# Two PSUM copies moved from ScalarE to VectorE in a pipelined attention and MLP block

**Profiler page.** The page is one execution under the profiler, slowest core; times in us unless marked ns, Lnnn a source line. Parts: engine busy times, 40 slices in busy tenths (PEclk is TensorE's granted clock), DMA queues, the critical chain, the costliest instruction groups (busy, mean ns, idle before and its releaser), DMA issues.

```text
span 2183.8 us, 47206 instructions
## 1 busy us (share of the span) xinstructions
PE 2040.6 (93%) x20438; PEld 846.7 (39%) x20438; DVE 1828.7 (84%) x2349; ACT 2012.7 (92%) x1428; POOL 1954.9 (90%) x600
## 2 busy tenths in 40 slices
PE   5667779999999999999999999999999999999887
PEld 1112224343434434343444434344443434344453
DVE  6787888988989898998989899898989989898521
ACT  5999999999999999999999999999999999999311
POOL 7999999999999999999999999999999999999000
PEclk9998999999999999999999999999999999999999
DMA  5001514252331515243241514225151522415250
GB/s 184 1 25 30 112 26 93 50 93 64 57 85 35 95 43 105 52 72 70 44 89 40 107 49 83 69 36 110 25 99 50 90 67 52 86 30 99 58 98 10
DMA packets 561359, 146.32 MB, mean 67 GB/s; under 512 B 531072, under 2 KB 548608, under 8 KB 560640
## 3 DMA queue, kind: packets, MB, share of 16 engines
q1 hardware_dynamic: 561152, 143.30, 32.4%
HBM read 88.15 MB, written 46.73 MB: 62 GB/s over the span
## 4 chain that ended last, share of the span: by engine, by line
PE 50%; ACT 33%; POOL 6%; DVE 5%; issue 4%; DMA 1%; SPq 0%; POOLq 0%; DVEq 0%
ACT zv L821 15%; ACT zp L821 14%; PE W L1049 12%; PE LB L946 12%; PE LD L946 10%; POOL zp L506 5%; PE W L1013 4%; PE W L1061 3%; PE W L1036 3%; PE W L989 2%; PE PD L989 2%; ACT hid L850 2%; DVE zv L595 2%; PE PD L903 1%; PE PA L903 1%
## 5 line engine op out<-in xcount | busy, mean ns | idle before, releaser
L595 DVE SCALAR_TENSOR_TENSOR zv<-pair,relR,PA 128x992 f32<-128x992 f32 (+7 forms) x1008 | 1186.8, 1213 | 25.2 <-PE LB L946 23.5
L506 POOL TENSOR_TENSOR zp<-dsub,pair 128x2048 f32<-128x2048 f32 (+1 forms) x272 | 1009.9, 3737 | 31.4 <-PE LD L946 18.2
L821 ACT ACTIVATE zp<-zp 128x1856 f32<-128x1856 f32 (+8 forms) x512 | 916.1, 1789 | 17.6 <-POOL zp L506 16.5
L821 ACT ACTIVATE zv<-zv 128x1856 f32<-128x1856 f32 (+8 forms) x512 | 915.1, 1787 | 0.0
L946 PE MATMUL LD<-zp,ctr 128*32 128x496 f32 (+7 forms) x4032 | 522.7, 582 | 43.1 <-ACT th L826 21.6
L946 PE MATMUL LB<-zv,ctr 128*32 128x496 f32 (+7 forms) x4032 | 522.1, 581 | 23.6 <-ACT zv L821 22.6
L506 POOL TENSOR_TENSOR zp<-pair,dsub 128x2048 f32<-128x2048 f32 x128 | 489.3, 3823 | 6.5 <-PE LD L946 6.3
L506 POOL TENSOR_TENSOR zp<-dshift,pair 128x2048 f32<-128x2048 f32 x112 | 428.0, 3821 | 29.2 <-PE LD L946 28.0
L1049 PE MATMUL W<-hid,h1t 128*128 128x512 f32 x512 | 247.9, 614 | 1.2 <-ACT hid L850 0.7
L1049 PE MATMUL W<-hid,h2t 128*128 128x512 f32 x512 | 240.8, 606 | 0.0
L946 PEld LDWEIGHTS LD<-zp,ctr 128*32 128x32 f32 x4032 | 112.2, 110 | 298.3 <-issue 181.9
(11 more groups left out here) (114 smaller groups left out, 1785.7 us busy)
## 6 DMA issues: line engine op xcount, KB each, us to landing
band<-band_scratch SPq DMA_DIRECT2D x128, 512.0 KB, 4.6
band_scratch<-ev SPq DMA_DIRECT2D x128, 256.0 KB, 3.7
dshift<-dsub SPq DMA_DIRECT2D x16, 512.0 KB, 4.4
band_scratch<-logit SPq DMA_DIRECT2D x4, 1152.0 KB, 13.1
shift_buf<-gmax SPq DMA_DIRECT2D x32, 130.0 KB, 2.4
xTp<-in_xT SPq DMA_DIRECT2D x16, 256.0 KB, 4.6
xTv<-shift_buf SPq DMA_DIRECT2D x16, 256.0 KB, 3.3
xTv<-in_xT SPq DMA_DIRECT2D x16, 256.0 KB, 2.6
```

What stands on the lines that cost most here:

```text
L506: pool.tensor_tensor(o, first_in, second_in, ALU.subtract).then_inc(zp_ready, 1)
L595: ins = dve.scalar_tensor_tensor(out=z[:, i, :, 0:w], in0=pair_at(par, BOND, lag, [[T, 2], [1, w]]), scalar=relR[:, 63 - lag:64 - lag], in ...
L821: act.activation(z, z, ACT.Gelu, bias=0.0, scale=sign).then_inc(g_ready, 1)
```

**Old kernel.**

| what | before |
|---|---|
| time, median of 3 runs | 2186.66 us (2185.32 to 2187.46) |
| profiled execution, its own time | 2185.52 us |
| its span in the profile | 2183.8 us |
| TensorE matmul busy | 2040.6 us (93%) |
| ScalarE busy | 2012.7 us (92%) |
| GpSimd busy | 1954.9 us (90%) |
| VectorE busy | 1828.7 us (84%) |
| mean of VectorE's copies out of PSUM at L671 (128 x 512 each) | 0.682 us |
| mean granted TensorE clock | 0.986 |

**Computes.**

```python
strain = disp_win - disp[:, :, :, None, :]           # 64 lags x 16 numbers per head and position
bond_act = gelu(strain @ W_strain + rel_emb @ W_pos)
bond_logits = (bond_act @ W_bond)[..., 0]
damage_act = gelu(strain @ W_dmg + b_dmg)
damage = sigmoid((damage_act @ W_dmg_out)[..., 0] + b_dmg_out[0])
logits = where(cmask, bond_logits - 10.0 * damage, -inf)
weights = softmax(logits, axis=-1)                   # over the 64 lags
out = einsum('bntd,bntde->bnte', weights, val_win) ... @ W_cproj

h = silu((x @ w1.T) * s1) * ((x @ w2.T) * s2)
h = gelu((h @ h1.T) * sh1)
h = gelu((h @ h2.T) * sh2)
ffn = (h @ w3.T) * s3

x = layernorm(x + attn(x))
x = layernorm(x + ffn(x))
```

**Modification.** Two copies from PSUM to SBUF, one of each per batch, are issued by VectorE and no longer by ScalarE: the copy of the maximum's rows (16 partitions x 512) and that of the transposed first norm (128 x 512). On ScalarE they stood at places 15 and 25 of the iteration; on VectorE they stand at places 18 and 28. All other entries of the tables are as before.

```diff
 ACT_AT = {
-    "tanh": [8, 19, 24, 33, 40, 48, 56, V1 + 1], "copy_max": V1 + 15, "exp": V1 + 23, "yT": V2 + 25,
-    "gate": [V2 + 26, V2 + 29, V2 + 36, V2 + 41], "h1": [V2 + 46, V2 + 53, V2 + 59, V3 + 2],
+    "tanh": [8, 19, 24, 33, 40, 48, 56, V1 + 1], "exp": V1 + 23, "gate": [V2 + 26, V2 + 29, V2 + 36, V2 + 41],
+    "h1": [V2 + 46, V2 + 53, V2 + 59, V3 + 2],
     "h2": [V3 + 13, V3 + 15, V3 + 20, V3 + 22],
 }
 DVE_AT = {
+    "copy_max": V1 + 18, "yT": V2 + 28,
...
+                def copy_max(b):
+                    ready(b, "maxTT")
+                    dve.tensor_copy(maxrow[:, 0:T], W[BANK["maxTT"]][0:H, :]).then_inc(w_free[BANK["maxTT"]], 1)
...
+                def y_transposed(b):
+                    ready(b, "yT")
+                    dve.tensor_copy(yT, W[BANK["yT"]][:, :]).then_inc(w_free[BANK["yT"]], 1)
...
                     if at(p, it, DVE_AT["lag_max"]):
                         lag_max(it - DVE_AT["lag_max"] // STEP)
+                    if at(p, it, DVE_AT["copy_max"]):
+                        copy_max(it - DVE_AT["copy_max"] // STEP)
...
                         first_norm(it - DVE_AT["norm1"] // STEP, (par + DVE_AT["norm1"] // STEP) % 2)
+                    if at(p, it, DVE_AT["yT"]):
+                        y_transposed(it - DVE_AT["yT"] // STEP)
...
-                def copy_max(b):
-                    ready(b, "maxTT")
-                    act.activation(maxrow[:, 0:T], W[BANK["maxTT"]][0:H, :], ACT.Copy).then_inc(w_free[BANK["maxTT"]], 1)
...
-                def y_transposed(b):
-                    ready(b, "yT")
-                    act.activation(yT, W[BANK["yT"]][:, :], ACT.Copy).then_inc(w_free[BANK["yT"]], 1)
...
-                    if at(p, it, ACT_AT["copy_max"]):
-                        copy_max(it - ACT_AT["copy_max"] // STEP)
...
-                    if at(p, it, ACT_AT["yT"]):
-                        y_transposed(it - ACT_AT["yT"] // STEP)
```

**Outcome.** About level: a run takes 0.15% more time than it did.

| | before | after |
|---|---|---|
| time, median of 20 runs each | 2186.49 us (2184.59 to 2187.90) | 2189.68 us (2186.90 to 2191.70) |
| ratio to before, with its 95% interval | | 1.0015 (1.0010 to 1.0021) |
| profiled execution, its span | 2183.8 us | 2187.9 us |
| TensorE, ScalarE busy over the span | 2040.6, 2012.7 us | 2051.8, 2001.4 us |
| VectorE, GpSimd busy over the span | 1828.7, 1954.9 us | 1844.2, 1953.8 us |

A forecast was written before the change was run, and what follows sets the result against it. TensorE and ScalarE were taken as full, with TensorE's idle time capping the gain at 12.8 us. Won 0.54 us less lost 0.47 gave 1 us over 16 batches; a lean to more gain made it 2184 us, range 2175 to 2194.

The forecast's parts named there:

- Both engines full, so only TensorE's idle time can be won: Steady part: TensorE busy 124.20 and ScalarE 124.57 of 125.00 us, so relief returns only TensorE's idle time, capped at 12.8 us.
- The last product's wait of 0.44 us comes back: Before the last product: TensorE's 0.44 us idle for ScalarE's GELU is won a batch.
- The spread of the maximum starts 0.17 us later, behind VectorE's copy: At the maximum's broadcast: VectorE's copy goes behind the difference and ends near 1176.3, so 0.17 us is lost.
- The norm's copy ends 0.1 us earlier and the gate product with it: Before the first gate product: VectorE's copy ends near 1202.4, ScalarE's ended at 1202.48; 0.1 us won.
- The second norm, pushed by the copy, makes the up product 0.30 us late: At the first up product: the second norm frees its bank at 1203.72 instead of 1203.04; 0.30 us lost.
- The step that failed: Around the gate products: VectorE's push was counted only at the first up product, as 0.30 us lost.
- the prediction's sum: Per batch: won 0.44 + 0.1 = 0.54 us, lost 0.17 + 0.30 = 0.47 us; 1 us over 16 batches.
- some of the lost time may coincide with waits already there: Over the batch's lost time: the reason given for leaning slightly to a larger gain; no separate size given.
- The named way to a loss: At the up product: TensorE arrives 0.44 us earlier and only waits longer; about 2193 us, with slower overall given 0.25.
- a lean to a gain: On the whole time: a slight lean to a gain larger than the 1 us difference; forecast 2184 us, faster 0.36.

**Why the prediction was wrong.**

**The main cause of the measured loss.** The copy of the transposed norm adds 0.60 us a period to a stretch in which TensorE ends up waiting for VectorE, and what ScalarE's relief wins in another stretch, 0.36 us, is less. A batch period has stretches that different engines pace, and the two copies lie in two of them. In the stretch around the gate products VectorE paces: it works without a gap from the combine, which starts when TensorE's contraction is done, to the eviction that TensorE waits for. VectorE's timeline of the kernel before:

```profile
1201.07 0.69 DVE L628 SCALAR_TENSOR_TENSOR logit<-th,LB 128x512 f32<-128x512 f32 x1 [0.24 <-PE LB L946]
1201.68 1.36 DVE L694 TENSOR_SCALAR rows<-W,mv,rstd 128x128 f32<-128x128 f32 x4
...
1209.42 0.68 DVE L671 COPY ev<-W 128x512 f32<-128x512 f32 x1
```

and of the kernel after, with the copy of the transposed norm in the run:

```profile
1201.64 0.69 DVE L629 SCALAR_TENSOR_TENSOR logit<-th,LB 128x512 f32<-128x512 f32 x1 [0.24 <-PE LB L947]
1202.24 0.68 DVE L720 COPY hid<-W 128x512 f32<-128x512 f32 x1
1202.84 1.36 DVE L699 TENSOR_SCALAR rows<-W,mv,rstd 128x128 f32<-128x128 f32 x4
...
1210.59 0.68 DVE L676 COPY ev<-W 128x512 f32<-128x512 f32 x1
```

From combine to eviction it is 8.35 us before (1209.42 - 1201.07) and 8.95 after (1210.59 - 1201.64). The copy's 0.60 us from its start to the next start go into the run undiminished, and TensorE's way from the last product to the transposition behind the eviction becomes 0.62 us longer (20.21 to 20.83 us). The two ends of this way hardly change: the combine starts 11.03 us behind the last product before and 11.06 after, the transposition 0.83 us behind the start of the eviction before and 0.82 after. With this copy alone moved the period grew by 0.60 us and the kernel took 2195.2 us against 2187.25; with both moved copies cut to eight columns (the gate and up products then read a constant in place of the norm) this run took 8.42 us (1205.35 - 1196.93) and the kernel 2182.0 us.

In the stretch ahead of the last product ScalarE paces. ScalarE's timeline of the kernel before has this run, from a GELU that follows TensorE to the GELU that the last product waits for, with the copy of the maximum's rows in it:

```profile
1150.36 0.60 ACT L850 ACTIVATE hid<-W 128x512 f32<-128x512 f32 x1
...
1175.09 0.57 ACT L831 ACTIVATE gmax<-PD 16x512 f32<-16x512 f32 x1
...
1189.33 0.57 ACT L850 ACTIVATE hid<-W 128x512 f32<-128x512 f32 x1
```

It is 38.97 us long, and after the change, without the copy, 38.49 us:

```profile
1151.28 0.60 ACT L855 ACTIVATE hid<-W 128x512 f32<-128x512 f32 x1
...
1189.77 0.60 ACT L855 ACTIVATE hid<-W 128x512 f32<-128x512 f32 x1
```

With the maximum's copy alone moved it is 38.49 us as well (1147.64 to 1186.13), the period is 0.36 us shorter, and the kernel took 2181.95 us, 5.3 us less than before. Of the 0.48 us by which the run became shorter, 0.36 are won: the product now starts 0.81 us behind the start of the GELU that it needs (1190.58 - 1189.77), where it was 0.71, and no wait for that GELU is listed any more, so TensorE's own work, with the spread of the maximum 0.13 us later, now sets its start. So +0.60 us for the norm's copy and -0.36 for the maximum's make the +0.24 us a period that the traces show, over twelve such periods 2.8 of the 3.2 us of the times.

**Both engines full, so only TensorE's idle time can be won.** That there was little to win held: the best of the measured kernels won 5.3 us. But the shares were read for more than they say. The busy shares, 124.20 and 124.57 us of 125.00, are true of the whole and hide that each engine paces in its own stretch. The period, taken as 125.00 us, is 125.71. And the idle column was taken as all of TensorE's waits: the wait of 0.25 us before the up product after the change is in no idle entry. The Trainium skill, "Perfetto Trace Analysis", "Identifying the Most-Contended Engine", warns that matmul busy time is no good measure of the distance to the limit, because matmuls are pipelined; this trace agrees, since in the steady part from 550 to 1795 us, at a granted clock of 1.00 in both, TensorE was busy for 1237.07 us before and 1238.24 after, though it got less done there after the change, at the longer period. The same section advises to optimize the most occupied engine first. Of the two copies taken from the fullest engine, the one in ScalarE's own stretch brought 5.3 us, and the other brought nothing: in the kernel with the norm's copy alone moved, TensorE waits 0.44 us for ScalarE's GELU before the last product exactly as before.

**The last product's wait of 0.44 us comes back.** Right: the product started 0.51 us earlier against the step before. It was due to the maximum's copy alone; with both copies moved and ScalarE kept as loaded as before by spare copies, a wait of 0.36 us stood there again and the kernel took 2195.9 us, 8.6 us more than before.

**The spread of the maximum starts 0.17 us later, behind VectorE's copy.** Right in kind, measured 0.13 us.

**The norm's copy ends 0.1 us earlier and the gate product with it.** It did, by 0.13 us against the step before, but this is no gain: VectorE's run sets when the stretch ends. In the kernel with short copies the gate product came 0.23 us earlier, and 0.28 us were lost again at the transposition that waits for VectorE's eviction.

**The second norm, pushed by the copy, makes the up product 0.30 us late.** Right: 0.25 + 0.10 = 0.35 us, and 0.05 behind it.

**The step that failed** is the end of the sum around the gate products, where a later consumer of VectorE's queue was put at nothing. The prediction followed the push of 0.68 us to its first consumer on TensorE, the up product, and stopped. VectorE has no gap behind the second norm, so the push went on to the eviction, for which TensorE already waited 0.19 us before the change, and added 0.32 us. This second consumer is missing in the prediction's sum, and it is more than the whole difference it found between gains and losses. With this 0.32 us as measured, the prediction's own numbers give 0.17 + 0.30 + 0.32 - 0.54 = +0.25 us a period, near the measured +0.24; the agreement is closer than its terms, since all measured steps give 0.13 + 0.40 + 0.32 - 0.64 = +0.21. The hope that "some of the lost time may coincide with waits already there" had it the wrong way round: a wait for VectorE that is already there is the sign that VectorE paces there and that more work adds to it.

**The named way to a loss** was that TensorE, reaching the up product 0.44 us earlier, would only wait longer there, with about 2193 us. That isn't what happened: the 0.51 us before the last product stayed won, and with the maximum's copy alone moved, in which that product also starts 0.51 us earlier against the step before, the kernel gained 5.3 us. The loss is VectorE's longer run.

**The size.** The forecast was 2184 us with a lean to a gain, and the time is 2189.68 us: inside the range of 2175 to 2194 us and within 0.2% of the time before, but on the slower side, by 0.15%. The 2184 us lie below what the prediction's sum gives (about 1 us under the time before), by the lean alone, and the lean had the wrong sign. That the time is so near all the same is no merit of the sum, as the missing 0.32 us a period are 3.8 us over twelve periods, more than the whole measured difference.

**What to carry to other kernels.**

When work goes from one full engine to another with slack, ask for each piece which engine paces the stretch that it leaves and the stretch that it enters: start from a wait of TensorE, name the engine it waits for, and follow that engine back without a gap to what released it. A piece taken out of such a run can win most of its length (0.36 of 0.48 us here), a piece put into one costs its whole length (0.60 us), and a piece taken out elsewhere wins nothing, even on an engine that is busy 99.7% of the time. Follow a push down the engine's queue to every consumer until the first gap, not only to the first, and compare starts, since modelled ends can hide a wait.

**What the runs showed of the hardware.**

- In a back-to-back run an instruction costs its start-to-start time and not its listed duration. The same 128 x 512 copy out of PSUM is listed with 0.68 us on VectorE and takes 0.60 from its start to the next (1202.24 to 1202.84); on ScalarE it is listed with 0.58 us and takes 0.48 (1201.90 to 1202.38). A copy of 16 partitions is as long as one of 128: 0.57 us on ScalarE and 0.67 on VectorE; eight columns are listed with 0.16 us on VectorE for 128 partitions and 0.15 for 16.
- VectorE's run shows strict order: each instruction behind the new copy starts about 0.60 us later against the combine (the second norm 1.20 us behind it, where it was 0.61), and none goes ahead. The Trainium skill, "PSUM — Partial Sum Buffer", "Engine vs sequencer instructions", calls the queues of ScalarE, VectorE and GpSimd strict FIFO; the trace agrees.
- The move left the lengths of the other long instructions as they were: VectorE's differences had a mean of 1213 ns before and 1214 after, GpSimd's 3737 and 3732 ns, and ScalarE's GELUs 1789 and 1788 ns.
